# Holding the first half's gathers back until the second chain has its indices, in the last stage of a four-layer decoder

### Which function is being tuned?

```python
def _L3_attn_ref(X, ...):                 # L = 4 layers, 8 heads of 16
    for i in range(L):
        Yr = _retention(_layer_norm(X, ln_scale, ln_bias), Wq[i], Wk[i], ...) + X
        X = gelu(_layer_norm(Yr, ln_scale, ln_bias) @ W1[i]) @ W2[i] + Yr
    return X

def _L3_xattn_ref(k, v, q, mask, ...):    # H = 16 heads, NK = 5 places, 6404 context rows
    K, V = k @ Wk.T + bk, v @ Wv.T + bv
    Qp = q @ Wq.T + bq
    off = Qp @ Woff.T + boff
    loc_x = mod(ref + off + loc, sign_lens)
    ix = ((loc_x / (key_len - 1) * 2.0 - 1.0 + 1.0) * key_len - 1.0) / 2.0
    i0, dx = floor(ix), ix - floor(ix)
    sk = 0.5 * ((1 - dx) * gather(K, i0) + dx * gather(K, i0 + 1))
    sv = 0.5 * ((1 - dx) * gather(V, i0) + dx * gather(V, i0 + 1))
    attn = softmax((Qp / sqrt(HD) * sk).sum(-1))
    return (attn @ sv) @ Wo.T + bo

def _L3_ffn_ref(x, W1, b1, W2, b2):       # E = 8 experts, two per row
    h = mod((x[:, 0] + x[:, 1]).astype(int32), E)
    for e in range(E):
        w = any([h, mod(h + 1, E)] == e) / 2
        acc += w * (relu(x @ W1[e] + b1[e]) @ W2[e] + b2[e])

x = x + _L3_attn_ref(_layernorm(x), ...)
x = x + _L3_xattn_ref(ctx_1024, ctx_1024, _layernorm(x), ...)
x = x + _L3_ffn_ref(_layernorm(x), ...)
```

### Which lines change?

GpSimd no longer waits for the first half's indices and then for the second half's. It waits once, before the first gather, for the indices of the last half (`CHUNKS_OF_T - 1` is 1). The gathers, their order, the ring of four buffers and all other engines' programs stay as they are.

```diff
         @block.gpsimd
         def _(pool):
             for t in range(NT):
-                if t % CHUNK == 0:
-                    pool.wait_ge(vector_done, by_dve("index", t // CHUNK))
+                if t == 0:
+                    pool.wait_ge(vector_done, by_dve("index", CHUNKS_OF_T - 1))
                 if t >= 4:
                     pool.wait_ge(vector_done, by_dve("used", t - 4))
                 for j in range(HN):
```

### What did one profiled run look like?

How to read it: one execution, slowest core, us unless ns; L and a number is a source line. 1 busy time by engine, 2 the same in 40 slices (tenths; PEclk the granted TensorE clock), 3 DMA queues, 4 the chain that set the end, 5 groups by cost and what they waited for, 6 DMA issues and landing times. The chain is left out here.

```text
span 6180.5 us, 82959 instructions
## 1 busy us (share of the span) xinstructions
PE 4319.4 (70%) x31970; PEld 1559.0 (25%) x31970; DVE 3667.5 (59%) x7693; ACT 2628.5 (43%) x4771; POOL 756.9 (12%) x842
## 2 busy tenths in 40 slices
PE   5956999544699999999964899999877641134224
PEld 2333444333122222222242122222134320012011
DVE  5464666556877777777345998998724650137122
ACT  2522666224366666666611587888730110001001
POOL 0000000002000000000002000000000027722772
PEclk9878999767799999999976899999988875567567
DMA  0020000024000000000004001100014000000000
GB/s 13 1 62 10 15 11 9 15 100 155 18 12 10 3 12 12 12 12 1 1 6 104 1 12 19 17 12 12 1 15 147 13 5 13 12 5 5 13 13 8
DMA packets 119874, 141.87 MB, mean 23 GB/s; under 512 B 48269, under 2 KB 96620, under 8 KB 116846
## 3 DMA queue, kind: packets, MB, share of 16 engines
q1 hardware_dynamic: 77870, 118.15, 7.6%
q0 software_dynamic: 20480, 10.53, 1.1%
q10 hardware_dynamic: 21128, 7.88, 0.5%
HBM read 103.35 MB, written 33.14 MB: 22 GB/s over the span
## 5 line engine op out<-in xcount | busy, mean ns | idle before, releaser
L1480 ACT ACTIVATE probs<-ps 128x512 f32<-128x512 f32 x3264 | 1734.3, 598 | 763.0 <-PE ps L1425 762.9
L1515 DVE CUSTOM_DVE_ANT_0 junk<-ps,mask 128x512 bf16<-128x512 f32 (+1 forms) x1664 | 1049.1, 678 | 362.5 <-PE ps L1387 346.4
L1510 DVE TENSOR_REDUCE maxima<-ps 128x2 f32<-128x1024 f32 (+1 forms) x832 | 956.2, 1199 | 110.6 <-PE ps L1387 104.2
L1441 PE MATMUL ps<-probs,vstack 128*9 128x512 f32 x6528 | 873.0, 596 | 0.4 <-ACT probs L1480 0.4
L1425 PE MATMUL ps<-qturned,kturned 52*128 52x512 bf16 x3264 | 792.8, 385 | 83.7 <-ACT probs L1480 64.8
L1387 PE MATMUL ps<-kturned,qturned 49*128 49x512 bf16 (+1 forms) x3328 | 704.6, 392 | 110.8 <-DVE maxima L1510 35.7
L3172 POOL DMA_INDIRECT line<-table,index x640 | 644.8, 1008 | 876.9 <-DVE index L3545 483.5
L1418 PE MATMUL ps<-maskT,lower 128*128 128x512 fp8e5 x1632 | 562.3, 387 | 63.5 <-ACT probs L1480 15.1
L1425 PEld LDWEIGHTS ps<-qturned,kturned 52*128 52x128 bf16 x3264 | 196.2, 93 | 791.8 <-ACT probs L1480 462.1
L1387 PEld LDWEIGHTS ps<-kturned,qturned 49*128 49x128 bf16 x3328 | 166.3, 95 | 492.7 <-DVE maxima L1510 200.3
L1418 PEld LDWEIGHTS ps<-maskT,lower 128*128 128x128 bf16 x1632 | 123.5, 96 | 598.6 <-ACT probs L1480 433.4
(11 more groups left out here) (718 smaller groups left out, 4826.6 us busy)
## 6 DMA issues: line engine op xcount, KB each, us to landing
raw<-in_mask_BxSxS_if SPq DMA_DIRECT2D x8, 3202.0 KB, 13.2
kturned<-keys_parts SPq DMA_DIRECT2D x192, 102.0 KB
table<-lines SPq DMA_DIRECT2D x51, 256.0 KB, 3.0
line<-table,index POOLq DMA_INDIRECT x640
keys_parts<-parts SPq DMA_DIRECT2D x24, 384.0 KB, 2.7
vstack<-values_heads SPq DMA_DIRECT2D x16, 459.0 KB, 16.5
lose<-in_mask_SxS_bc SPq DMA_DIRECT2D x32, 128.0 KB
values_heads<-vall SPq DMA_DIRECT2D x2, 1728.0 KB, 10.4
```

Source lines behind the costliest of these rows:

```text
L1441: last = nc.tensor.matmul(k.ps[at:at + HD + 1, 3, :], vstack[:, p % 2, a, t, :], probs[:, (h * KT + t) % slots, a, :], start=(t < 2), stop ...
L1480: nc.scalar.activation(probs[:, u % slots, a, :], k.ps[:, (2 * u + a) % 3, :], ACT.Exp, scale=(1.0 if maskT is None else 1.0 / STEP8)).the ...
L1510: nc.vector.tensor_reduce(dst, ring(e).rearrange("p (a n) -> p a n", a=2)[:, :, 0:hi - lo], AX.X, ALU.max).then_inc(ring_free[at % 2], 1)
L1515: nc.vector.tensor_tensor_reduce(junk[:, at % 2, a * BANK:a * BANK + hi - lo], ring(e)[:, a * BANK:a * BANK + hi - lo], mask8[:, 4 * b + m ...
```

### How fast was the old version?

| what | value |
|---|---|
| time, median of 3 runs | 6183.48 us (6180.24 to 6185.01) |
| span of the profiled execution | 6180.5 us |
| TensorE busy | 4319.4 us (70%) |
| VectorE busy | 3667.5 us (59%) |
| ScalarE busy | 2628.5 us (43%) |
| GpSimd busy | 756.9 us (12%) |
| gathers (line 3172) | 640, 644.8 us busy, mean 1008 ns |

### Did it help?

New time over old: 1.0113, so slower.

| | before | after |
|---|---|---|
| time, median | 6184.24 us (6180.24 to 6186.04, 4 runs) | 6252.05 us (6249.23 to 6257.69, 4 runs) |
| span of the profiled execution | 6180.5 us | 6247.4 us |

The change makes the kernel 1.13% slower: the ratio of after to before is 1.0113, with a 95% interval of 1.0098 to 1.0127. That is 68 us, where 47 were forecast. The median lies 0.05 us above the stated range; the profiled execution, 6249.23 us, lies inside it.

What follows compares the result with a forecast made beforehand. GpSimd's gathers were taken to set the end: second indices at 5285, plus 842 us of gathers, plus 100 us after the last, gives 6227 us, on the measured median 6230 us; range 6204 to 6252.

Steps and rivals of the forecast that it cites:

- The second chain of layers gets faster without gathers beside it: Second half's layers: without gathers, indices come at about 5285 instead of 5655 us, 370 us won.
- The allowance of 10 us: Second chain's first two layers: TensorE, lacking filler matmuls, runs at 1.2 GHz more; 10 us allowed, an estimate.
- this cost: Second chain beside the first half's gathers: 612 us from index to index, against 217.4 us for the first chain without gathers.
- All gathers then stand behind the indices and set the end: GpSimd after the second indices: 640 gathers, 320 newly on the path, add 422 us less 4; first-half posts and experts fit between.
- The duration of the 640 gathers: GpSimd's block of gathers after the second indices: 842 us, at 1.32 us each.
- the undisturbed pace: GpSimd's gathers early in the second chain: 1.25 us each, 0.946 busy and 0.30 between.
- The other side of the bet: GpSimd's 640 gathers at 1.25 us take 800 us: 6188 us, no change; chance of a time within 0.2%: 8%.

### Why the direction was right and the size too small

**Main cause.** The end of this kernel is set by GpSimd's gathers, then 100.0 us of work behind the last. The change puts all 640 gathers behind the second half's indices instead of 320. That lengthens the block of gathers on the path by 443.5 us (865.0 instead of 421.5) and lets it begin only 376.6 us earlier. The difference is 66.9 us, the difference of the two spans (6247.4 and 6180.5). Delaying half as many gathers, the tiles 2 and 3 of the first half, gave 6219 us, between 6184 and 6252.

**The second chain of layers gets faster without gathers beside it: right.** The forecast was indices at about 5285; they came at 5282. The chain took 240.0 us instead of 612.0. The allowance of 10 us for the two layers without filler matmuls was a little large. From the second chain's first rotation (5056.8) to the end of its indices (5282.1) it took 225.3 us, 8 us more than the same stretch of the first chain, 217.4.

**Why the gathers slowed the chain.** The prediction read this cost from the trace and did not say where it arises. It is TensorE: beside gathers its results come at one matmul record per 2.8 us, whatever the size, once a first few are through. (In this program an f32 product leaves two records and a transpose one.) VectorE's own work is not what grows. These are the windows of the second chain in the kernel before and in the kernel after, with 620 records of TensorE and 160 to 161 us of VectorE in both:

```profile
5043.00:5655.00 612.00, 158.93 (x620) 90.48 (x620) 161.41 (x363) 40.60 (x79) 321.33 (x320) 0.61 0.06 9
```

```profile
5042.00:5282.00 240.00, 142.92 (x620) 81.94 (x620) 160.39 (x363) 40.61 (x79) 0.00 (x0) 0.81 0.00 0
```

Sixty extra bf16 matmuls put beside gathers held the next result back to 152.4 us after their start. In the second chain of the kernel before, results behind 8 matmul records came 22.4 us and behind 16 came 44.9 us after the ones ahead of them:

```profile
5080.41 0.75 DVE L3457 TENSOR_SCALAR qv<-ps,parity 128x512 f32<-128x512 f32 x1 [18.04 <-DMA rows<-in_ctx]
...
5102.81 0.69 DVE L3461 TENSOR_TENSOR kvm<-ps,blocks 128x512 f32<-128x512 f32 x1 [20.27 <-DMA rows<-in_ctx]
...
5147.68 2.35 DVE L3469 TENSOR_TENSOR prod<-ps,within 128x1024 f32<-128x1024 f32 x2 [42.63 <-DMA rows<-in_ctx]
```

(These are VectorE's operations of the kernel before that wait for TensorE's products.) So the overlap was a poor bargain, but still one: 420 us of gathering hidden behind the chain cost the chain 372 us. Giving it up loses the other 48 us. The rest of the 66.9 us is 23 us of slower gathers, told below, less some 4 us that the second half's gathers used to wait between their indices (5654.9) and their start (5659.0).

**All gathers then stand behind the indices and set the end: right.** They began at 5282.4, and the experts and posts of the first half fitted between them.

**The duration of the 640 gathers: the term that was mis-sized.** The prediction took 842 us, the mean pace of the two shorter blocks, for the one long block. It took 865.0, 23 us more. With the indices 3 us earlier than forecast, this is the gap of 20 us between the forecast 6227 and the 6247.4 of the profile. Behind it stands a reading that failed: the prediction called 1.25 us the undisturbed pace, as if other engines' work made the rest slower. But in the kernel after, 56 us in which nothing but gathers ran held only 41 of them. The gathers start about 1.25 us apart at first and 1.40 us apart once some 220 have been issued without a break. The kernel before has two blocks of 320 with 195 us between them, so it had the fast start twice (181 and 232 gathers); the kernel after has it once (226), and its last 319 gathers took 447 us. That a break gives the fast pace back was shown: with a wait of 42.3 us put in the middle of the block, the second 320 gathers took 419 us, and with one of 5.3 us the fast pace came back for 31 gathers only and the kernel took 6254 us, as without the wait. The kernel with the long wait took 6270 us, as the break cost more than the pace gave back.

**The other side of the bet.** A pace of 1.25 us for all 640 gathers, which would have given no change, was named as the strongest way to miss. The pace moved, but to the other side. The range reached up to 6252 us and the median was 6252.05: an error of 0.05 us in the edge, but of 22 us in the forecast of 6230.

### What carries over to other kernels?

When work on a slow issuing engine is held back to free another engine, price both sides in the same unit: here 420 us of gathers cost the chain beside them 372 us, so even this heavy interference was cheaper than a serial order. Do not take the mean pace of short bursts for a long unbroken one; look at the start and the end of a burst in separate windows, and at what follows a break. Where every engine looks idle beside one busy engine, compare the time at which a matmul is on record with the time at which its consumer starts.

### What did the runs show of the hardware?

- GpSimd issues these indirect DMAs (one gathered line for each of 128 partitions) 1.25 us apart at first and 1.40 us apart after 206 to 237 of them (181 in the first block of the kernel before, which ran beside the second chain). A break of 42.3 us restored the fast pace for 221 gathers, one of 5.3 us for 31. This is like a debt of 0.15 us for each fast gather that a break pays back (226 fast ones would owe 34 us, an estimate from these numbers, which 42.3 us cover and 5.3 us do not), but the runs do not show where it is held: the first operation on a finished tile started within some 2 us of the end of its last gather's issue, in the slow stretch as in the fast one.
- Beside such gathers TensorE's results come at one matmul record per 2.80 us, 128x512 bf16 as well as 128x128 f32, after a handful at full pace. The granted clock was 0.50 (1.2 GHz) in most such windows, but half the clock explains a factor of two at most, and the first forty of sixty added matmuls started 0.28 us apart. Why it is so was not settled. The Trainium skill says in "SBUF — State Buffer", Who interferes with whom, that DMA never contends with a compute engine, having ports of its own; the measured 2.80 us show an interference all the same, whether in those ports or elsewhere.
- At nearly every post one gather beside VectorE's two-input multiplications took 2.1 to 2.2 us and the next two 1.22 us each, instead of 0.95. The Trainium skill's "GPSIMD Engine Reference", Key points, has GpSimd share its interfaces to SBUF with VectorE and contend with instructions that have two SBUF inputs; the trace agrees, and at about 1.8 us a post it is a small part of the block.
